# Graph attention on eight cores: logit rows of six pairs by DMA, another load order, and free PSUM banks

## The diff under test

- The logit rows of pairs 1 to 6 are no longer transposed on TensorE. The two columns are stored to an internal tensor in HBM, 4 bytes for each partition and graph, and read back broadcast to all 128 partitions. Both DMAs are issued from the queue of the loads and stores, each pair's read behind its write, and all of the stores of results stand behind the sixth read. Pairs 0 and 7 keep the transposes.
- The loads of adjacency 0 and of x 1 go ahead of that of the value weights, and x 1 comes in two halves.
- Pair 1's norm goes by graph on VectorE, as pair 0's does, in place of centring on ScalarE.
- The eight PSUM banks are one tensor, and tables choose the bank of each product; a step waits for what last used its bank.
- Small buffers, of statistics, scores and row sums, have a place for each pair in place of a ring of three.
- The order of the steps is new on all four compute engines, and the fillers go from 18 to 12.

The core of the diff:

```diff
-    R2, R3 = 3, 3
+    R = 3
+    BY_GRAPH = 2
+    QKV_BANK = ((2, 3), (2, 1), (0, 4), (5, 7), (0, 1), (5, 7), (2, 3), (7, 6))
+    V_BANK = (0, 5)
+    HALF_BANK = ((0, 1), (4, 6))
+    TURN0_BANK = (None, None, 3, 6, 3, 7, 3, 4)
+    TURN1_BANK = (3, 4, 0, 0, 5, 3, 6, 0)
+    SCORE_BANK = (7, 1, 4, 6, 1, 5, 2, 7)
+    LOGIT_BANK = (5, None, None, None, None, None, None, 5)
+    P2_BANK = ((3, 2), (0, 6), (5, 4), (4, 1), (1, 6), (2, 2), (5, 6), (3, 6))
+    H01_BANK = ((0, 2), (4, 6), (6, 4), (4, 2), (0, 5), (3, 5), (7, 2), (7, 1))
+    S2_BANK = ((7, 1), (5, 0), (3, 1), (4, 2), (2, 4), (1, 0), (6, 4), (4, 3))
+    S1_BANK = ((3, 0), (7, 0), (3, 7), (1, 7), (4, 3), (2, 0), (0, 5), (1, 2))
+    FOLD_BANK, CONST_BANK = 5, 6
+    BY_DMA = (1, 2, 3, 4, 5, 6)
...
-        turn0_bank = ps("turn0_bank", [P, 512])
-        turn1_bank = ps("turn1_bank", [P, 512])
-        qkv_bank = ps("qkv_bank", [P, G, 512])
-        part_bank = ps("part_bank", [P, G, 512])
-        h01_bank = ps("h01_bank", [P, G, 512])
...
+        banks = ps("banks", [P, 8, 512])
...
+        def turned(b):
+            return banks[:, b].rearrange("p (c g n) -> p c g n", c=C, g=G)
+
+        def score_rows(p):
+            return banks[0:G, SCORE_BANK[p], 0:N]
+
+        def score_cols(p):
+            return banks[:, SCORE_BANK[p], N:N + G]
+
+        def logit_rows(p):
+            return banks[:, LOGIT_BANK[p], 0:G * N].rearrange("p (g n) -> p g n", g=G)
...
+            def send_logits(p):
+                for g in range(G):
+                    sp.wait_ge(p2_saved[g], p + 1)
+                sp.dma_start(si_kept[p].rearrange("g n -> n g"), p2s[:, p % R, :, SI],
+                             allow_slow_non_contiguous=True).then_inc(si_sent[p], 16)
+
+            def spread_logits(p):
+                sp.wait_ge(si_sent[p], 16)
+                sp.dma_start(si_row[:, p].rearrange("p g n -> p (g n)"),
+                             si_kept[p].rearrange("g n -> (g n)").unsqueeze(0).broadcast_to([P, G * N])
+                             ).then_inc(si_in[p], 16)
+
...
-            load_first_x(0)
-            load_first_x(1)
-            load_w0()
+            load_x_half(0, 0)
+            load_x_half(0, 1)
+            load_wqk()
             load_adjt(0)
-            load_x(1)
+            load_x_half(1, 0)
+            load_x_half(1, 1)
+            load_wv()
             load_x(2)
             load_w2()
             load_fold()
...
-            for p in range(PAIRS - 1):
-                store_y(p)
+            send_logits(1)
+            spread_logits(1)
+            send_logits(2)
+            spread_logits(2)
+            send_logits(3)
...
+            spread_logits(6)
+            store_y(0)
+            store_y(1)
+            store_y(2)
+            store_y(3)
+            store_y(4)
+            store_y(5)
+            store_y(6)
+            store_last_y(1)
             store_last_y(0)
...
+            def split_half(g):
+                act.wait_ge(half_turned[g], 2)
+                act.activation(h0_hi[:, 1, :, g], turned(HALF_BANK[1][g])[:, :, g], ACT.Copy).then_inc(second_hi[g], 1)
...
-                    act.wait_ge(b1_ready, p - R3 + 1)
-                    act.wait_ge(si_done, p - R3 + 1)
+                if p >= R:
+                    act.wait_ge(s2_done[g], p - R + 1)
+                    act.wait_ge(b1_ready, p - R + 1)
+                    if p - R in BY_DMA:
+                        act.wait_ge(si_sent[p - R], 16)
+                    else:
+                        act.wait_ge(si_done, rows_made(p - R))
...
             def leaky_logits(p):
-                if p >= R2:
-                    act.wait_ge(e_ready, p - R2 + 1)
+                if p >= R:
+                    act.wait_ge(e_ready, p - R + 1)
                 act.wait_ge(b1_ready, p + 1)
-                act.wait_ge(si_done, p + 1)
-                for g in range(G):
-                    last = act.activation(leaky[:, p % R2, g], logit_rows[:, g], ACT.Prelu,
-                                          bias=b1[:, p % R2, g:g + 1], alpha=SLOPE)
+                if p in BY_DMA:
+                    act.wait_ge(si_in[p], 16)
+                else:
+                    act.wait_ge(si_done, rows_made(p))
+                for g in range(G):
+                    last = act.activation(leaky[:, p % R, g], si_row[:, p, g] if p in BY_DMA else logit_rows(p)[:, g], ACT.Prelu,
+                                          bias=b1[:, p, g:g + 1], alpha=SLOPE)
                 last.then_inc(leaky_ready, 1)
 
...
+            def norm_half(p, g):
+                dve.wait_ge(x_half[p][g], 16)
+                dve.bn_stats(out=stats0[:, p, g], in_=xs[:, p, g]).then_inc(half_stats[g], 1)
+                dve.wait_ge(half_stats[g], p + 1)
+                dve.memset(carrier_first[:, p, g:g + 1], 0.0)
+                dve.bn_aggr(out=mv0[:, p, g], in_=stats0[:, p, g]).then_inc(half_mv[g], 1)
+                dve.wait_ge(half_mv[g], p + 1)
+                dve.tensor_scalar(out=xn0[:, p, g], in0=xs[:, p, g], scalar1=mv0[:, p, g, 0:1], scalar2=0.0,
+                                  op0=ALU.subtract, op1=ALU.max).then_inc(half_xn[g], 1)
...
+            def split_half(g):
+                dve.wait_ge(second_hi[g], 1)
+                dve.tensor_tensor(out=h0_lo[:, 1, :, g], in0=turned(HALF_BANK[1][g])[:, :, g],
+                                  in1=h0_hi[:, 1, :, g].bitcast(F32), op=ALU.subtract).then_inc(second_lo[g], 1)
...
             def logits_to_rows(p, **free):
-                turn1_free(**free)
+                bank_free(**free)
                 for g in range(G):
                     pe.wait_ge(p2_saved[g], p + 1)
-                    last = nc.tensor.transpose(logit_rows[:, g], p2s[:, p % R3, g, SI:SI + 1].broadcast_to([P, P]),
+                for g in range(G):
+                    last = nc.tensor.transpose(logit_rows(p)[:, g], p2s[:, p % R, g, SI:SI + 1].broadcast_to([P, P]),
                                                ident[:, :])
                 last.then_inc(si_done, 1)
...
-            warm_up(4)
-            first_turn(0)
-            warm_up(1)
-            first_turn(1)
+            warm_up(4, 7)
+            turn_half(0, 0)
+            turn_half(0, 1)
             first_qk(0)
             first_qk(1)
-            warm_up(1)
+            warm_up(3, 7)
+            adjacency_k(0, 0)
+            adjacency_k(0, 1)
+            turn_half(1, 0)
+            warm_up(5, 7)
+            first_v(1)
+            turn_half(1, 1)
+            scores_to_rows(0)
             first_v(0)
-            adjacency_k(0, 1)
-            adjacency_k(0, 0)
-            first_v(1)
-            scores_to_rows(0, first=1)
-            warm_up(8)
-            softmax_to_columns(0)
-            warm_up(4)
-            transpose_xn0(1, x1=1)
-            fold_logit_weights(first=1)
             qkv_hi(1, 1)
             qkv_hi(1, 0)
-            transpose_xn1(0, fold=1)
+            transpose_xn0(2)
+            softmax_to_columns(0)
             qkv_lo(1, 1)
+            fold_logit_weights()
             qkv_lo(1, 0)
-            transpose_xn0(2, h0=1)
+            qkv_hi(2, 1)
+            transpose_xn0(3)
+            qkv_hi(2, 0)...
```

More of the change, by code:

```diff
@@ L111, in build @@
[L111 to L116, removed]
+        h0_hi, h0_lo = sb("h0_hi", [P, R, C, G, N], F32R), sb("h0_lo", [P, R, C, G, N], F32R)
+        qkvs = sb("qkvs", [P, R, G, QKV])
+        qak = sb("qak", [P, PAIRS, G, E])
+        wcol = sb("wcol", [P, PAIRS, G])
+        wbias, wexp = sb("wbias", [G, PAIRS]), sb("wexp", [G, PAIRS, N])
@@ new lines, in build @@
+        leaky, edge_e = sb("leaky", [P, R, G, N]), sb("edge_e", [P, R, G, N])
+        alpha = sb("alpha", [P, R, G, N])
+        h01 = sb("h01", [P, R, G, 2 * D])
+        rsum1, rinv = sb("rsum1", [P, PAIRS, G]), sb("rinv", [P, PAIRS, G])
+        si_row = sb("si_row", [P, PAIRS, G, N])
+        si_kept = nc.dram_tensor("si_kept", [PAIRS, G, N], F32, kind="Internal").ap()
+        u = sb("u", [P, R, G, D])
+        hb = sb("hb", [P, R, G, D])
+        banks = ps("banks", [P, 8, 512])
+        AK = QKV
@@ new lines, in turned @@
+        def turned(b):
[6 more added lines that the diff above has]
+            return banks[:, LOGIT_BANK[p], 0:G * N].rearrange("p (g n) -> p g n", g=G)
+        x_half = [sem_g(f"x_half{p}_") for p in range(BY_GRAPH)]
+        x_in = [None] * BY_GRAPH + [sem(f"x_in{p}") for p in range(BY_GRAPH, PAIRS)]
@@ L155, in build, with rows_made @@
         alpha_ready = sem("alpha_ready")
+        si_sent, si_in = {p: sem(f"si_sent{p}") for p in BY_DMA}, {p: sem(f"si_in{p}") for p in BY_DMA}
+        def rows_made(p):
+            return sum(q not in BY_DMA for q in range(p + 1))
         h01_done, h01_saved, h0b_ready = sem_g("h01_done"), sem_g("h01_saved"), sem("h0b_ready")
@@ L316, in _ @@
             deviation0(2)
+            sum_biases()
+            deviation0(3)
             split_w2()
+            split_w01(0)
+            split_logit_weights()
```

(272 more changed lines are left out.)

701 lines of the change are left out of this document (278 added, 423 removed).

## The program it belongs to

```python
h = maximum(layernorm(x), 0)
# layer 0
q, k = split(h @ W_qk.T, 2); v = h @ W_v.T
w = softmax(sum((q @ k.T) / 8 * adj, axis=-1), axis=nodes)
x = x + w * v
h = maximum(layernorm(x), 0)
# layer 1
Xw = h @ Wv + bv
sj = Xw @ aw[:d]; si = Xw @ aw[d:]
e = leaky_relu(sj[None, :] + si[:, None] + ab, 0.2)
A = adj * exp(e); T = A / (sum(A, axis=-1) + 1e-12)
x = x + relu(h @ Wk[0] + bk[0] + (T @ h) @ Wk[1] + bk[1] + (T @ T @ h) @ Wk[2] + bk[2])
```

## Baseline

| | before |
|---|---|
| median of 3 runs | 104.49 us (104.18 to 104.88) |
| profiled execution, span | 102.4 us on the slowest core, 100.0 to 102.4 over the cores |
| TensorE matmul busy | 93.4 us (91%) |
| VectorE busy | 70.0 us (68%) |
| ScalarE busy | 62.1 us (61%) |
| GpSimd busy | 34.4 us (34%) |

### Its profile

How to read it: one execution, slowest core, us unless ns; L and a number is a source line. 1 busy time by engine, 2 the same in 40 slices (tenths; PEclk the granted TensorE clock), 3 DMA queues, 4 the chain that set the end, 5 groups by cost and what they waited for, 6 DMA issues and landing times.

```text
span 102.4 us, 1931 instructions; the slowest of 8 cores (100.0 to 102.4 us)
## 1 busy us (share of the span) xinstructions
PE 93.4 (91%) x530; PEld 78.1 (76%) x530; DVE 70.0 (68%) x271; ACT 62.1 (61%) x144; POOL 34.4 (34%) x65
## 2 busy tenths in 40 slices
PE   3994999999999999999999999999999989999840
PEld 3782989887889697898788989977778678887320
DVE  0702789769986884879782976468999673917790
ACT  5145377789969867695649777633953716366100
POOL 3123179758319304090012045005332700050400
PEclk9999999999999999999999999999999999999999
DMA  2469998860000000002000000000022002220014
GB/s 71 125 123 225 333 265 193 261 210 0 3 0 0 0 0 6 0 0 102 0 3 0 0 10 0 0 0 0 10 95 90 13 6 102 106 102 0 0 51 154
DMA packets 5666, 6.81 MB, mean 67 GB/s; under 512 B 789, under 2 KB 3862, under 8 KB 5656
## 3 DMA queue, kind: packets, MB, share of 16 engines
q1 hardware_dynamic: 5656, 6.69, 22.0%
HBM read 4.60 MB, written 2.10 MB: 65 GB/s over the span
## 4 chain that ended last, share of the span: by engine, by line
PE 74%; DMA 7%; DVE 7%; issue 3%; ACT 3%; SPq 2%; DVEq 1%; ACTq 0%
PE h_bank L920 8%; PE h_bank L923 7%; PE h_bank L921 7%; DMA adjts<-adjt_dram 7%; PE turn_bank L929 6%; PE part_bank L1057 5%; PE qkv_bank L994 5%; PE part_bank L1063 5%; PE part_bank L920 5%; PE qkv_bank L1001 4%; PE qkv_bank L995 4%; PE part_bank L923 4%; PE part_bank L921 4%; PE qkv_bank L1011 4%; PE h_bank L1084 2%
## 5 line engine op out<-in xcount | busy, mean ns | idle before, releaser
L472 ACT ACTIVATE h<-h_bank,rstd 128x512 f32<-128x512 f32 x16 | 11.0, 690 | 15.7 <-PE h_bank L923 15.5
L281 POOL TENSOR_TENSOR h<-h,const_all 128x512 f32<-128x512 f32 x8 | 10.3, 1291 | 21.4 <-ACT h L472 21.4
L920 PE MATMUL h_bank<-w_hi,h_hi 128*128 128x512 f32 x32 | 14.2, 443 | 0.3 <-DVE h_lo L706 0.3
L921 PE MATMUL h_bank<-w_lo,h_hi 128*128 128x512 f32 x32 | 12.6, 395 | 0.0
L929 PE MATMUL turn_bank<-ident,xn 128*128 128x128 f32 x64 | 10.4, 285 | 0.2 <-DVE xn L616 0.2
L994 PE MATMUL qkv_bank<-w_hi,h_hi 128*128 128x384 f32 x28 | 10.1, 359 | 0.2 <-ACT h_hi L406 0.2
L1063 PE MATMUL part_bank<-u,alpha 128*128 128x256 f32 x32 | 9.7, 401 | 0.6 <-DVE u L730 0.6
L737 DVE SCALAR_TENSOR_TENSOR hb<-part_bank,rinv,h 128x256 f32<-128x256 f32 x16 | 7.5, 478 | 3.8 <-PE part_bank L1063 3.6
L923 PE MATMUL h_bank<-w_hi,h_lo 128*128 128x512 f32 x32 | 10.0, 394 | 0.0
L1057 PE MATMUL part_bank<-p2s,alpha 128*128 128x257 f32 x32 | 9.8, 392 | 0.2 <-DVE hb L737 0.2
L995 PE MATMUL qkv_bank<-w_lo,h_hi 128*128 128x384 f32 x28 | 9.5, 338 | 0.0
(11 more groups left out here) (94 smaller groups left out, 215.2 us busy)
## 6 DMA issues: line engine op xcount, KB each, us to landing
xs<-x_dram SPq DMA_DIRECT2D x7, 256.0 KB, 7.5
out_dram<-xs SPq DMA_DIRECT2D x7, 256.0 KB, 2.0
adjts<-adjt_dram SPq DMA_DIRECT2D x8, 128.0 KB, 6.1
w_f<-w_wk_dram SPq DMA_DIRECT2D x3, 256.0 KB, 5.2
xs<-x_dram SPq DMA_DIRECT2D x2, 128.0 KB, 2.2
w_f<-wv_t_dram SPq DMA_DIRECT2D x1, 256.0 KB, 5.4
wvt_f<-w1v_t_dram SPq DMA_DIRECT2D x1, 256.0 KB, 7.0
out_dram<-xs SPq DMA_DIRECT2D x2, 128.0 KB, 1.8
```

Of the source, the lines that this page charges most:

```text
L281: pool.tensor_tensor(out=h01[:, p % R3, :, 0:D], in0=h01[:, p % R3, :, 0:D], in1=const_all[:, 0:D].unsqueeze(1).broadcast_to([P, G, D]), o ...
L472: act.activation(h01[:, p % R3, g], h01_bank[:, g], ACT.Copy, scale=rstd1[:, p, g:g + 1]).then_inc(h01_saved[g], 1)
L920: nc.tensor.matmul(out_, h_hi[:, c, g], w_hi_[:, c], start=c == 0, stop=False)
L921: nc.tensor.matmul(out_, h_hi[:, c, g], w_lo_[:, c], start=False, stop=False)
```

## A guess before measuring

TensorE was taken to bound the kernel between fill and tail. From 104.5 us, the fill took off 2.7, the logit rows 1.3, banks and order 0.5, giving 100.0 us, between 98.2 and 102.3 us.

## On the chip

New time over old: 2.028, so slower.

| | before | after |
|---|---|---|
| median | 104.69 us (104.18 to 105.39, 4 runs) | 214.52 us (211.76 to 217.21, 4 runs) |
| profiled execution, span of the slowest core | 102.4 us | 210.0 us |
| spans over the cores | 100.0 to 102.4 us | 204.9 to 210.0 us |
| TensorE matmul busy | 93.4 us (91%) | 102.5 us (49%) |
| ScalarE busy | 62.1 us (61%) | 59.9 us (29%) |

The kernel takes twice as long: the ratio is 2.028, with a 95% interval of 2.010 to 2.045. The forecast was 100.0 us. In some executions of any of these kernels the cores of one die run some per cent longer at a lower clock; the ratio leaves out two such runs of the kernel after (215.67 and 217.21 us).

A forecast was written before the change was run, and what follows sets the result against it.

The forecast's parts named there:

- The landing of the column store: Logit rows' DMA round trips: a store lands in 2.0 us like a 256 KB one, two transfers 4 to 5 us each.
- The way to a slower kernel: ScalarE waits about 2.5 us each for rows of pairs 4 to 6, TensorE runs dry, about 106 us; slower chance 0.04.
- The overlap: Middle of the kernel: pairs come some 10 us apart, hiding most round trips; those of pairs 4 to 6 come closer.
- The fill: Before pair 1's heavy matmuls: reordered loads let them start near 13.1 us, 3.3 us earlier, 2.7 us counted.
- The transposes taken off TensorE: Logit rows: a pair's two transposes hold TensorE's chain 0.22 us; six pairs leave it, saving 1.3 us.
- Banks and order: Middle and tail: any bank for any product removes small waits for evictions, 0.5 us together.

## Looking back

### Why the prediction was wrong

The main cause: in each of six round trips the 256 logits are written to HBM as separate 4-byte writes side by side, and such a store lands in 8 to 22 us, with its read 4 to 17 us more. ScalarE, which works in order, stands at the rows for 112.4 us in all on the slowest core, and every engine stops behind it. With the rows made on TensorE again and all else of the change kept, the kernel took 101.62 us in place of 214.5. With the same 4-byte writes placed 512 bytes apart, and the read taken from another place, it took 100.37 us; with the writes packed and the read still from that other place, 185.5 us. So the packing of the writes is worth 85 us by itself, and reading back the packed bytes, in place of others, some 26 to 29 us more.

**The landing of the column store: this step failed.** The prediction took 2.0 us, the landing of a 256 KB store of results, as that of any store, and came to 4 to 5 us a trip, store and read. By bytes that looked safe, 1 KB against 256. But those 256 KB are long contiguous rows, and nothing in the profile before was a store of single elements next to one another. The packed columns took 18.6 us (median of the slowest core), nine times as long, and the read 5.6 us, 24 us a trip. A trip does take 5 us once the elements are apart and the read is of other bytes: 1.9 us for the store and 3.1 for the read. The Trainium skill's page DMA: Bandwidth & Descriptors (Rules for kernel authors) says that a strided last dimension "Lowers to one descriptor per element". The trace agrees, with 272 packets in the window of one store of 256 elements, but that alone is not the price, since as many writes 64 bytes apart landed in 1.9 us. The Trainium skill's page DMA: Bandwidth & Descriptors (Specifications) says that below 512 bytes the DMA engine reads, modifies and writes. No price of that shows here: 4 bytes written every 512 bytes and the full 512 bytes both landed in 1.9 us. Were writes into one 512-byte block the ones to delay each other, 4-byte writes 64 bytes apart, eight to a block, should be slower than those 512 bytes apart; both had a median of 1.9 us. Why packed writes are slow stays open: the runs do not tell whether it is the spacing below 64 bytes or that all of them go to one KB, and what holds them up inside is not seen in the traces.

**The way to a slower kernel: named, and far too small.** ScalarE waiting for the rows, with TensorE dry behind it, is just what happened. It was given three pairs, 2.5 us each, and 106 us; it was six pairs and 18.7 us each (112.4/6). The chance of 0.04 for a kernel slower by over 1% rested on the same landing time. Its sum was also a little off by its own terms: three waits of 2.5 us are 7.5, and 100.0 + 7 is 107, not 106. With quick stores (elements 512 bytes apart) waits of this size did come, 7.3 us in four, the longest 2.5, and the kernel took 100.37 us all the same, so they did not cost what they last.

**The overlap: too small for such trips.** Pairs some 10 us apart were to hide most of each trip. By my estimate from the landings on the slowest core, the six trips last 147 us in all, and ScalarE stood for 112.4 of them, so only some 6 us of each were hidden, of 24. With trips of 5 us (elements 512 bytes apart) it stood for 7.3 us of some 30, so there most was hidden, as forecast. The long trips also spread the work out: the stores of two pairs were issued 18 to 28 us apart, as ScalarE has to go on before the next pair's columns are there; only the fifth store went out while the rows before it were still awaited.

**The fill: right in size, by another bound.** Pair 1's heavy matmuls were to start near 13.1 us, 3.3 us earlier, of which 2.7 us were counted as gain. They start at 13.68 us in place of 16.41, 2.7 us earlier. The value weights were in at 9.26 us, before the bound of 11.1 us taken for them, and their split was done at 11.59 us. What set the start was TensorE's own order: fillers and pair 0's value product stand ahead, without a gap. That the start moved by just the 2.7 us counted is in part luck.

**The transposes taken off TensorE: about right in size.** 1.3 us were counted for six pairs. Between the kernel with rows on TensorE (101.62 us) and the one with elements 512 bytes apart (100.37 us, one run) lie 1.2 us. This is what is left after ScalarE's 7.3 us of waits in the second, and the runs of the first alone differ by 0.8 us, so the size is not shown closely.

**Banks and order: not told apart from nothing.** 0.5 us were counted for the middle and the tail. The change without its trips gained 2.9 us (by the interval of the ratio, 2.3 to 3.5). If all 2.7 us of the fill reach the end, 0.2 us are left, less than that interval can tell.

So the sum, 100.0 us, is near the time of this change with a store that lands in 2 us and quick reads (100.37 us). The range left out the one term whose size no row of the profile had shown.

### What to carry to other kernels

Price a transfer by a row of its own kind: how many separate pieces, how long each, and how close together they land, and not by its bytes. Where a profile has no such row, the landing is an open term and the range has to hold it. A column of single elements should not be packed into HBM by DMA with 4-byte writes side by side. Leave the turn on TensorE, which did it here for 0.22 us a pair, or write whole rows, or give each element 64 bytes of its own. The last makes the store quick, but is not a whole answer: with the elements apart, the runs read a row of x and not the elements, so what reading them back costs is not measured. And a wait for a DMA placed in the middle of an engine's fixed order stops everything behind it, so ask first what stands next in that order.

### What the runs showed of the hardware that I had not expected

- 256 writes of 4 bytes landed in 1.9 us with 512 or with 64 bytes between them, and in 7 to 26 us packed at 4 bytes (over the three kernels with packed columns). Writing 128 times the bytes, 512 for each element, also landed in 1.9 us.
- The delay is shared by neighbouring cores: with the old order and the trips alone, one core of each pair landed its store after about 8 us and the other after about 16, as if 512 writes took turns at 31 ns each (an estimate, 8 us/256).
- The early core's read pays for it: 13.7 us to landing against 5.6 us on the late core. A read of the same size, of other bytes, took 3.1 us in the kernel with no packed stores, and about 3 us in most trips of the one with them. Reads of the packed bytes took at least 4.0 us.
- A store can be outstanding for 19 us with its queue's packets at 0.2% of the DMA engines' time from 43 to 60 us. The busy share of the DMA engines did not tell when this store would land.
